# Moving wide indirect gathers between the stages of a graph-convolution kernel

**Trace summary.** The page is one execution under the profiler, slowest core; times in us unless marked ns, Lnnn a source line. Parts: engine busy times, 40 slices in busy tenths (PEclk is TensorE's granted clock), DMA queues, the critical chain, the costliest instruction groups (busy, mean ns, idle before and its releaser), DMA issues.

```text
span 959.8 us, 13751 instructions
## 1 busy us (share of the span) xinstructions
PE 455.2 (47%) x2922; PEld 342.6 (36%) x2946; DVE 719.8 (75%) x2596; ACT 515.9 (54%) x1350; POOL 679.3 (71%) x652
## 2 busy tenths in 40 slices
PE   3455655776777698987772510054002665400000
PEld 1345543544554465654442510054002554300000
DVE  6887898787787887658776977777957999497700
ACT  7676784666567566665570516464356555036510
POOL 6676777777774577776766758774887777777673
PEclk9665665566678799998995755557555787655555
DMA  6799993999921476764557949999699998444110
GB/s 172 213 296 287 297 320 113 290 330 332 324 80 60 155 237 211 252 209 169 182 182 233 298 138 266 306 337 333 168 295 312 360 291 297 130 135 171 43 50 28
DMA packets 216934, 213.63 MB, mean 223 GB/s; under 512 B 18770, under 2 KB 198859, under 8 KB 216815
## 3 DMA queue, kind: packets, MB, share of 16 engines
q1 hardware_dynamic: 186159, 142.20, 47.8%
q0 software_dynamic: 26336, 44.55, 17.2%
q10 hardware_dynamic: 4320, 25.56, 6.6%
HBM read 116.83 MB, written 121.34 MB: 248 GB/s over the span
## 4 chain that ended last, share of the span: by engine, by line
DVE 43%; PE 12%; issue 12%; POOL 11%; DMA 11%; ACT 5%; DVEq 3%; ACTq 0%; SPq 0%; POOLq 0%
DVE area L1192 7%; DMA G<-part_rows,s0r 4%; POOL part_rows L764 4%; POOL G L748 3%; DVE AC L1816 3%; POOL out_rows L807 3%; PE hp L2187 2%; PE segp L2187 2%; DMA area<-x_and_z_of_nodes 2%; DVE area L1814 2%; DMA area<-src_low_rows 2%; DMA AC<-src_low_rows 2%; ACT LATE L973 2%; ACT area L973 2%; DVE UT L1928 2%
## 5 line engine op out<-in xcount | busy, mean ns | idle before, releaser
L706 POOL DMA_INDIRECT G<-x_in,srci x196 | 210.4, 1073 | 75.6 <-issue 54.8
L716 POOL DMA_INDIRECT x_and_z_of_nodes<-area,sum_rows x140 | 141.2, 1009 | 69.2 <-ACT area L944 38.1
L973 ACT ACTIVATE area<-area,AC 128x128 f32<-128x128 f32 x299 | 117.5, 480 | 42.0 <-DVE AC L1824 40.8
L911 ACT ACTIVATE UT<-segp,UT 128x1 f32 x168 | 43.9, 261 | 85.4 <-PE segp L2083 65.2
L2330 PE MATMUL segp<-ZERO 128*128 128x390 f16 (+1 forms) x34 | 15.7, 461 | 156.2 <-DVE EC L1844 155.3
L748 POOL DMA_INDIRECT G<-part_rows,s0r x70 | 71.1, 1016 | 22.8 <-issue 18.0
L944 ACT ACTIVATE area<-hp,zero,inv 128x512 f32<-128x512 f32 x72 | 54.4, 776 | 59.5 <-PE hp L2187 35.6
L2083 PE MATMUL segp<-SX,G 128*128 128x128 f32 x336 | 76.9, 414 | 5.0 <-ACT SX L887 3.3
L2083 PEld LDWEIGHTS segp<-SX,G 128*128 128x128 f32 x336 | 70.2, 314 | 5.6 <-ACT SX L887 3.6
L807 POOL DMA_INDIRECT out_rows<-UT,idx x58 | 57.3, 988 | 21.0 <-issue 17.1
L739 POOL DMA_INDIRECT UT<-x_and_z_of_nodes,idx x58 | 59.2, 1021 | 17.7 <-issue 17.7
(11 more groups left out here) (487 smaller groups left out, 1533.4 us busy)
## 6 DMA issues: line engine op xcount, KB each, us to landing
part_rows<-area SPq DMA_DIRECT2D x36, 768.0 KB
area<-x_and_z_of_nodes SPq DMA_DIRECT2D x30, 832.0 KB, 8.9
x_and_z_of_nodes<-ZERO SPq DMA_DIRECT2D x24, 1024.0 KB
x_and_z_of_nodes<-x_in SPq DMA_DIRECT2D x24, 1024.0 KB
area<-x_in SPq DMA_DIRECT2D x23, 832.0 KB, 7.8
out_rows<-area ACTq DMA_DIRECT2D x23, 832.0 KB, 5.4
LATE<-x_in SPq DMA_DIRECT2D x7, 832.0 KB
out_rows<-LATE ACTq DMA_DIRECT2D x7, 832.0 KB, 5.1
```

The lines of the kernel that those rows point to most:

```text
L706: g.indirect_dma_start(G[:, slot, 0:D], None, x, bass.IndirectOffsetOnAxis(ap=srci[:, c:c + 1].bitcast(u32), axis=0), bounds_check=last_no ...
L716: g.indirect_dma_start(XZ2, bass.IndirectOffsetOnAxis(ap=sum_rows[:, c:c + 1], axis=0), HS3[:, q % 2, j, 3 * D:4 * D], None, bounds_check= ...
L973: last = a.activation(XLS[b][:, k], XLS[b][:, k], ACT.Identity, bias=shift[:, b, r:r + 1], scale=rs[:, b, r:r + 1])
```

**Timings so far.**

| | us |
|---|---|
| median of 3 runs | 960.87 |
| lowest, highest run | 958.69, 963.0 |
| profiled execution, first to last instruction | 959.8 |
| VectorE busy | 719.8 (75%) |
| GpSimd busy | 679.3 (71%) |
| ScalarE busy | 515.9 (54%) |
| TensorE matmul busy | 455.2 (47%) |
| 58 wide gathers, GpSimd busy | 59.2 |
| 58 indirect output stores, GpSimd busy | 57.3 |

**Task.**

```python
def _edge_conv(x, src, dst, edge_attr, W, b, denom):
    msg = jnp.concatenate([x[src], edge_attr], axis=1) @ W + b
    s = jax.ops.segment_sum(msg, dst, num_segments=x.shape[0])
    return s / denom[:, None]
...
h = _edge_conv(x, src, dst, edge_attr, W0, b0, denom)
outputs = [h]
for W, b in ((W1, b1), (W2, b2), (W3, b3)):
    cat = jnp.concatenate(outputs, axis=1)
    z = _edge_conv(cat, src, dst, edge_attr, W, b, denom)
    outputs.append(z)
...
x = _layernorm(x + outputs[-1], axis=-1)
```

**Modification.** One tuple gives the borders between the six places of the 58 wide gathers in GpSimd's program order. Before, the six places hold 8, 2, 6, 2, 8 and 32 gathers; after, 15, 4, 14, 3, 0 and 22. The order of the gathers among themselves stays. Gathers up to the last border share one semaphore, which VectorE waits on at the first batch of the tail; the rest are split over seven.

```diff
-FPHASES = (0, 8, 10, 16, 18, 26)
+FPHASES = (0, 15, 19, 33, 36, 36)
 FLATE = [FPHASES[-1] + 2 * ((FB - FPHASES[-1]) // 2 * i // 7) for i in range(8)]
 FGROUP = [0 if i < FPHASES[-1] else max(k for k in range(7) if FLATE[k] <= i) + 1 for i in range(FB)]
```

**After the run.** The edit saved 0.67% of the run time.

| | before | after |
|---|---|---|
| median, us | 960.74 (6 runs) | 956.01 (6 runs) |
| lowest, highest run, us | 958.69, 963.7 | 951.44, 958.23 |
| ratio, 95% interval | | 0.9933 (0.9912 to 0.9955) |
| profiled execution, own time, us | | 956.39 |
| its span, first to last instruction, us | 959.8 | 954.6 |

By the ratio the kernel became faster by 0.67% (0.45 to 0.88), which is 6.4 us of 960.7. The two medians in the table lie closer together, by 4.7 us (0.5%), and in 12 later runs the same change came to 0.9950 (0.9926 to 0.9974); so the gain is some 0.5 to 0.7%. No engine does less work: the busy sums differ by under 2 us. What changed is who waits.

The account below looks back on a forecast made before the run. The prediction took VectorE's wait for round 3's last sums, set by GpSimd's late rows, as what earlier rows could shorten: 960.9 - 8.3 + 0.9 = 953.5 us, range 948.5 to 960.5.

Parts of the forecast that it names:

- all 18 moved gathers fit into GpSimd's idle time: Ahead of and behind updates 1 and 2: gathers fit with 0.3 to 0.7 us to spare, costing 0 to 1.5 us in total.
- the ten gathers which leave the tail bring nothing: In the tail: output rows already wait 3.61 us for ScalarE, so fewer gathers only lengthen that wait; gain nothing.
- 8.3 us of VectorE's idle time at the end of round 3: From 811 to 831.2 us: VectorE waits for last sums; earlier rows remove 8.3 us and the tail shifts with it.
- 0.9 us is lost where the rounds start: At the rounds' starts: rows queue behind the moved gathers, a loss of about 1 us, entered as 0.9 us.
- The strongest way to not faster: Round 3 saves nothing at VectorE's pace, fits before updates 1 and 2 overflow 1 to 2 us each: about 964 us.

**Why the prediction was right in its direction and too large in one term.**

The main cause of the outcome: eight wide gathers left GpSimd's order in round 3, so that its 70 narrow gathers ended at 815.9 instead of 826.4 us, and VectorE's wait for the last sums fell from 8.1 to 2.1 us. Moving only these eight into GpSimd's idle gaps gave a ratio of 0.9931 (0.9910 to 0.9952), the whole change 0.9933 (0.9912 to 0.9955) and, run again, 0.9950 (0.9926 to 0.9974); taking ten gathers out of the tail alone gave 1.0002 (0.9981 to 1.0023).

- That all 18 moved gathers fit into GpSimd's idle time ahead of and behind the two updates: held to within 1 us. GpSimd started update 1 0.97 us behind VectorE's scaling before and after (566.00 - 565.03 and 564.45 - 563.48). It started update 2 1.42 us behind it instead of 0.96, and 1.86 us behind it in the second execution of the change, where the gathers ran right up to it.
- That the ten gathers which leave the tail bring nothing: held. GpSimd's wait for ScalarE ahead of the last 40 stores grew from 3.61 to 17.38 us, and with the tail alone shortened the time did not move. The step has a bound on the other side, which the prediction did not need: with round 3's eight put into the tail, 40 gathers instead of 32, GpSimd ran through without a gap, and of the 4.5 us that round 3 gained 2.4 us were left at the last 40 stores (ratio of the times 0.9967, 0.9948 to 0.9985).
- That 8.3 us of VectorE's idle time at the end of round 3 go away with earlier rows: this is the term that was mis-sized, though the mechanism was right. The round became 5.61 us shorter in the profiled execution: VectorE's idle time there fell from 8.3 to 2.1 us, and its work in that stretch grew from 11.90 to 12.49 us. Over all profiled executions the round took 91.44 to 94.54 us between the marks in the five without wide gathers in it, and 98.11 and 96.72 us in the two with eight; the means lie 4.2 us apart. So the 8.3 us were read from one execution in which VectorE waited long; in the other with eight its waits for the last sums were 6.3 us instead of 8.1. And the term took for granted that VectorE would not wait again once the rows were early. But TensorE could not run far ahead of it: a group's sums need a free bank, and VectorE, which empties the banks (L1858), works on its chunks in between. TensorE's timeline at the end of round 3 after the change:

```profile
811.00 0.48 PE L2330 MATMUL segp<-ZERO 128*128 128x390 f16 x1 [4.26 <-DVE UT L1858]
811.28 1.94 PE L2336 MATMUL segp<-G,EC 128*128 128x130 f32 x8
813.01 0.53 PE L2330 MATMUL segp<-ZERO 128*128 128x390 f16 x1
813.34 1.94 PE L2336 MATMUL segp<-G,EC 128*128 128x130 f32 x8
...
818.54 0.33 PE L2330 MATMUL segp<-ZERO 128*128 128x390 f16 x1
818.71 1.06 PE L2336 MATMUL segp<-G,EC 128*128 128x130 f32 x8
```

  The bank came free at 811.0 us, behind the last chunk of the round on VectorE; seven groups of sums were still to be done, the first of them 1.94 us long, and VectorE then waited 1.71 + 0.37 us for TensorE. Over the round TensorE's waits for rows fell from 26.2 us to none, and its waits for VectorE to empty a bank rose from 6.3 to 27.5 us.
- That 0.9 us is lost where the rounds start, for rows that queue behind the moved gathers: the profiled execution lost 1.81 us from update 2's scaling to early in round 3. Round 3's first rows were gathered later there, 52.86 us behind the scaling instead of 51.62, but what is seen on VectorE is another thing: its waits for chunk loads were 12.2 us instead of 10.3. That the gathers cause them is not shown: with fourteen gathers behind round 2 the stretch took 65.32 and 65.84 us, with six, as before the change, 63.51, 63.73 and 64.82 us in three kernels.
- The strongest way to not faster, VectorE's pace setting round 3's last sums while the updates start 1 to 2 us late each, came in part. VectorE's pace does set the sums now, as TensorE's 27.5 us of waiting for it show, but only after 5.61 us were gained; and only update 2 started later, by 0.46 and 0.90 us.

So 8.3 less 0.9 us was forecast, and 6.4 us (4.3 to 8.5) was measured by the ratio, 4.7 us by the medians. Both terms missed to the same side: with what the profiled execution showed in their place the sum is 960.9 - 5.6 + 1.8 = 957.1 us, against a median of 956.0. No run shows that the ten gathers beside the eight added anything.

Over the whole execution before, VectorE was busier (75%) than GpSimd (71%), and in round 3 from 736 to 811 us too (97% against 77%). The gain lay in the 20 us behind that, where VectorE was busy 59% and waited for sums of rows that GpSimd issued, busy 77% there. The Trainium skill's page "Perfetto Trace Analysis", in its section "Identifying the Most-Contended Engine", says to optimize the engine with the highest occupancy first. The trace agrees for these 20 us taken by themselves (GpSimd, 15.63 of 20.20 us), and would have pointed at VectorE over the whole execution.

After the change, round 3's narrow gathers last 1.0 us on GpSimd, and their rows land a median 5.6 us from issue. The Trainium skill's page "Perfetto Trace Analysis", in its section "DMA Instruction — SWDGE (GPSIMD)", says that a DMA instruction of GpSimd ends in the profile when its descriptors (the orders to the DMA engines) are written, not when the data has moved. The trace agrees in that the 1.0 us end long before the rows are there; what GpSimd does in them no row shows.

**What to carry to other kernels.**

An engine that issues DMAs in program order can be short of time in one stage and idle in the next; work that nothing in the busy stage depends on belongs in the idle gaps, each filled to less than what its wait shows (gaps left with 4.2 and 6.0 us of idle time did as well here as gaps filled to the end). Before sizing the gain by the idle time of the engine that waits, look at what else paces the engine in between: once the rows are early, the next wait, here TensorE's for a bank that the waiting VectorE itself empties, takes its place. Read the size of such a wait from more than one execution: here it was 8.1 us in one and 6.3 us in another. And a stage with slack has an edge: ten gathers fewer in the tail changed nothing, but eight more cost about half of what round 3 had gained.

**What the runs showed that was not expected.**

The seven extra gathers straight ahead of update 1, 128 rows of 1 KB each, left no trace on its start: its first indirect DMA followed VectorE's scaling by 0.97 us before and after the change. And the groups of eight matmuls at the end of round 3 were not of one length. After the change TensorE stood still for 4.26 us, and the two groups behind that took 1.94 us each, at a granted clock of 0.50 from 811.0 to 815.0 us (1.2 GHz, the lower of its two levels). TensorE worked on, and the groups from 816.4 to 820.0 us took 1.06 us, at a clock of 1.00 (2.4 GHz). So a wait can be paid a second time, in slower sums behind it: against 1.06 us each, the first three groups (1.94, 1.94 and 1.19 us) lost 1.9 us, and VectorE's remaining wait was 2.1 us. That the one made the other is not shown, and not each wait does this: at 800.24 us, behind a wait of 3.59 us, the first group took 1.05 us at a clock of 1.00, and only the next two 1.83 and 1.82 us. Nor is it new: before the change the groups behind waits of 5.17 and 4.92 us for rows took 2.10 us.
